# A selective scan with a feed-forward layer: the step times u through PSUM, and the carried state saved by another engine

**Profiler page.** The page is one execution under the profiler, slowest core; times in us unless marked ns, Lnnn a source line. Parts: engine busy times, 40 slices in busy tenths (PEclk is TensorE's granted clock), DMA queues, the critical chain, the costliest instruction groups (busy, mean ns, idle before and its releaser), DMA issues.

```text
span 951.0 us, 12539 instructions
## 1 busy us (share of the span) xinstructions
PE 723.0 (76%) x3968; PEld 549.1 (58%) x3968; DVE 715.0 (75%) x1027; ACT 452.2 (48%) x1012; POOL 630.5 (66%) x374
## 2 busy tenths in 40 slices
PE   2402202698799888899799779888899868999997
PEld 2201102587557664778367655777377727876883
DVE  4599879978797779967996989877996797831220
ACT  5556824764456535663376335653576244301100
POOL 4477899777777668778676977777776868730000
PEclk8555555799889999999899999999999979999999
DMA  8686575596547753595459554775378545941420
GB/s 330 207 292 189 174 251 145 132 274 192 142 91 228 231 167 89 164 300 184 101 135 273 177 144 114 223 254 167 89 198 232 161 129 154 266 136 50 150 90 22
DMA packets 59796, 167.50 MB, mean 176 GB/s; under 512 B 6976, under 2 KB 7360, under 8 KB 59728
## 3 DMA queue, kind: packets, MB, share of 16 engines
q1 hardware_dynamic: 33808, 72.28, 22.7%
q10 hardware_dynamic: 17856, 65.02, 19.6%
q0 software_dynamic: 8064, 29.36, 17.2%
HBM read 124.43 MB, written 12.85 MB: 144 GB/s over the span
## 4 chain that ended last, share of the span: by engine, by line
PE 41%; DVE 27%; issue 13%; ACT 11%; POOL 3%; DMA 3%; SPq 1%; ACTq 1%; DVEq 1%; POOLq 0%
PE ps L463 26%; PE ps L443 11%; DVE st L913 6%; DVE st L894 5%; DVE st L908 4%; ACT ps_da L604 3%; DVE ps_du L879 2%; ACT gate L535 2%; DVE ps L859 2%; DVE gu L963 1%; PE ps L410 1%; DMA low_parts<-gu 1%; DMA brow<-bc_rows 1%; POOL st L747 1%; PE ps L388 1%
## 5 line engine op out<-in xcount | busy, mean ns | idle before, releaser
L747 POOL TENSOR_TENSOR st<-st,crow 128x1024 f32<-128x1024 f32 x128 | 317.2, 2515 | 163.0 <-ACT carry L611 88.2
L463 PE MATMUL ps<-xhigh,whigh 128*128 128x256 f32 x1024 | 322.4, 315 | 48.7 <-DVE gu L963 37.7
L604 ACT ACTIVATE ps_da<-delta,decay 128x255 f32<-128x255 f32 (+1 forms) x512 | 221.2, 468 | 251.4 <-DVE st L913 130.8
L463 PE MATMUL ps<-xhigh,wlow 128*128 128x256 f32 x1024 | 294.2, 287 | 0.0
L463 PE MATMUL ps<-xlow,whigh 128*128 128x256 f32 x1024 | 293.7, 287 | 0.0
L443 PE MATMUL ps<-wd,gu 128*128 128x512 f32 x512 | 249.5, 620 | 24.7 <-DVE x L969 23.0
L463 PEld LDWEIGHTS ps<-xhigh,whigh 128*128 128x128 f32 x1024 | 198.5, 194 | 77.9 <-issue 40.7
L463 PEld LDWEIGHTS ps<-xlow,whigh 128*128 128x128 f32 x1024 | 199.5, 195 | 14.2 <-issue 14.1
L463 PEld LDWEIGHTS ps<-xhigh,wlow 128*128 128x128 f32 x1024 | 198.6, 194 | 0.0
L913 DVE TENSOR_TENSOR_SCAN st<-ps_da,carry,st 128x256 f32<-128x256 f32 x256 | 174.9, 732 | 2.7 <-DVE st L894 2.2
L443 PEld LDWEIGHTS ps<-wd,gu 128*128 128x128 f32 x512 | 94.9, 200 | 118.6 <-issue 99.1
(11 more groups left out here) (73 smaller groups left out, 546.8 us busy)
## 6 DMA issues: line engine op xcount, KB each, us to landing
wlow<-low_parts ACTq DMA_DIRECT2D x124, 512.0 KB, 4.2
acc<-st POOLq DMA_DIRECT2D x56, 512.0 KB, 6.0
brow<-bc_rows SPq DMA_DIRECT2D x64, 256.0 KB, 4.3
crow<-bc_rows SPq DMA_DIRECT2D x64, 256.0 KB, 3.4
gu<-in_w_gu SPq DMA_DIRECT2D x10, 512.0 KB, 5.8
low_parts<-gu SPq DMA_DIRECT2D x10, 512.0 KB, 5.1
xch<-in_x SPq DMA_DIRECT2D x4, 1024.0 KB, 8.0
wd<-in_w_down SPq DMA_DIRECT2D x8, 512.0 KB, 5.8
```

The lines of the kernel that those rows point to most:

```text
L463: mm = nc.tensor.matmul(bank[:, i * L:(i + 1) * L], weights, data[:, k, :], start=(k == 0 and m == 0), stop=(k == DT - 1 and m == 2))
L604: a = nc.scalar.activation(ps_da[i][:, e, 1 - h:], delta[h][:, et, 1 - h:], ACT.Exp, scale=decay[:, et, n:n + 1])
L747: nc.gpsimd.tensor_tensor(s[:], s[:], crow[n // 2 % 2][:, n % 2:n % 2 + 1, :].broadcast_to([P, ET, L]), ALU.mult).then_inc(scaled, 1)
```

**Starting point.**

- median of three runs: 952.22 us
- the profiled execution's own time: 952.83 us
- its span in the profile: 951.0 us
- busy: TensorE / VectorE: 723.0 us (76%) / 715.0 us (75%)
- busy: ScalarE / GpSimd: 452.2 us (48%) / 630.5 us (66%)
- chain that ended last: PE / DVE / ACT / POOL: 41% / 27% / 11% / 3%
- mean granted TensorE clock: 0.886

**Computes.**

```python
# per batch; 512 channels, 16 states per channel
u     = silu(conv(in_proj_w @ ctx) + conv_b)
delta = softplus(dt_proj_w @ dt_lo + dt_proj_b)      # the "step"
def step(state, xs):
    d_t, B_t, C_t, u_t = xs
    dA = exp(d_t[..., None] * A)
    state = state * dA + (d_t * u_t)[..., None] * B_t[:, None, :]
    return state, einsum('ben,bn->be', state, C_t)
y = (scan(step) + D * u) * silu(layernorm(x))
x = x + y
x = x + (silu(ln(x) @ w_gate.T) * (ln(x) @ w_up.T)) @ w_down.T
```

**Change tried.** ScalarE writes half of `delta` into the PSUM tile `ps_du`, and VectorE multiplies that tile by `u2` in place. The last columns of the even halves are copied to `carry` by GpSimd, as a product with a tile of ones, ahead of its own scaling of the same buffer; ScalarE's copy of them is gone. The tile of ones adds one memset, so the counts on `consts_made` rise by one (not shown).

```diff
+        ones = sb("ones", [P, ET, 1])
...
+            def copy_step(u, h):
+
+                wait(act, input_ready, NST * u)
+                act.wait_ge(delta_ready, u + 1)
+                nc.scalar.activation(ps_du[:], delta[h][:], ACT.Copy, scale=0.5).then_inc(step_copied, 1)
+
...
-            def save(u, b, n):
-
-                act.wait_ge(scanned, 2 * (NST * u + n + 1))
-                nc.scalar.activation(carry[:, :, n:n + 1], st[n % SBUFS][:, :, L - 1:L], ACT.Copy).then_inc(saved, 1)
...
             soften_more(0)
+            copy_step(0, 0)
             decays(0, 0, 0)
...
                     elif prepares and n == NST - 1:
+                        copy_step(u + 1, 1 - h)
                         decays(u + 1, 1 - h, 0)
-                    if scans and h == 0:
-                        save(u, b, n)
...
                 pool.wait_ge(scanned, 2 * (NST * u + n + 1))
+                s = st[n % SBUFS]
                 if h == 0:
-
+                    nc.gpsimd.tensor_tensor(carry[:, :, n:n + 1], s[:, :, L - 1:L], ones[:], ALU.mult).then_inc(saved, 1)
                     pool.wait_ge(saved, NST * b + n + 1)
-                s = st[n % SBUFS]
...
             def times_u(u, h):
 
-                dve.wait_ge(delta_ready, u + 1)
-                nc.vector.scalar_tensor_tensor(ps_du[:], delta[h][:], 0.5, u2[:], ALU.mult, ALU.mult).then_inc(du_ready, 1)
+                dve.wait_ge(step_copied, u + 1)
+                nc.vector.tensor_tensor(ps_du[:], ps_du[:], u2[:], ALU.mult).then_inc(du_ready, 1)
```

More of the change, by code:

```diff
@@ L176, in build @@
         du_ready = sem("du_ready")
+        step_copied = sem("step_copied")
         stats_step = sem("stats_step")
@@ L472, in _ @@
             project_dt(0, 1)
-            pe.wait_ge(consts_made, 4)
+            pe.wait_ge(consts_made, 5)
             def unit(b, h, inside):
@@ L788, in _ @@
             pool.memset(epsilon[:], EPS).then_inc(consts_made, 1)
+            pool.memset(ones[:], 1.0).then_inc(consts_made, 1)
             pool.memset(ident[:], 0.0).then_inc(consts_made, 1)
-            pool.wait_ge(consts_made, 3)
+            pool.wait_ge(consts_made, 4)
             pool.affine_select(out=ident[:], in_=ident[:], compare_op=ALU.not_equal, fill=1.0, base=0,
```

**Predicted.** VectorE was taken to set the pace, its step multiply holding up the next unit. Three transitions at about 5 us, three at 2.1, perhaps 1 for the first, less 1 for the exposed copy, gave 21 us: 931 us, range 924 to 941.

**Outcome.** New time over old: 0.9728, so faster.

| | kernel before | kernel after |
|---|---|---|
| median | 952.73 us (4 runs) | 926.94 us (4 runs, 925.57 to 928.81) |
| ratio, 95% interval | | 0.9728 (0.9700 to 0.9756) |
| span in the profile | 951.0 us | 923.7 us |
| VectorE / GpSimd / ScalarE busy | 715.0 / 630.5 / 452.2 us | 685.8 / 644.3 / 452.3 us |
| mean granted TensorE clock | 0.886 | 0.887 |

The account below looks back on a forecast made before the run.

Parts of the forecast that it names:

- The multiply waits for GpSimd because both inputs lie in SBUF: VectorE's end-of-unit multiply by u: eight take 34.0 us, 4254 ns each; about 1.2 us each expected from PSUM.
- The copy into PSUM takes 4.5 us off each even-to-odd multiply and 2.1 us off the others: Step multiply between units: three even-to-odd transitions gain 4.5 us each from it, three odd-to-even ones about 2.1 each.
- the prediction had about 1: Start of the kernel: the first copy by ScalarE lies exposed and costs about 1 us.
- With its own save GpSimd reaches delta earlier, worth some 0.5 us per transition: Even-to-odd transitions: GpSimd's scaling no longer waits for ScalarE's save, some 0.5 us of waiting gained at each of three.
- the 0.2 to 0.5 us estimated: GpSimd's save of the last columns: estimated cost 0.2 to 0.5 us in each of 64 places, out of idle time.
- the 88.2 us of GpSimd's waiting: Kernel before: waits of GpSimd's scaling for ScalarE's save sum to 88.2 us, one of them 7.15 us.
- The copy is hidden where ScalarE finds delta early; TensorE moves up with VectorE: Transitions: ScalarE's 1.06 us copy mostly hidden; nearly all of 21 us kept because TensorE stood idle behind the multiply.

**Why the prediction was right in its time and wrong in its cause.**

**The time.** The forecast was 931 us (924 to 941) and faster; measured were 926.94 us, ratio 0.9728. The total was right. It was composed of the wrong parts, and that they came to nearly the same sum is luck.

**The main cause.** It is the save of the last columns, moved from ScalarE to GpSimd: with it alone the kernel takes 927.55 us, ratio 0.9730, all of the gain. The larger part, 15.0 us, came with the instruction itself: with GpSimd making the save but still waiting for a copy on ScalarE, the ratio was already 0.9843. What that instruction changes is read from the traces. VectorE's multiply has both inputs in SBUF. Before, it began 0.4 us after the first of two scalings of GpSimd that ran 5.04 us without a gap, waited for both, and took 5.74 us. With a small save and a wait for it ahead of each scaling the multiply begins before the scaling and takes 1.23 us.

From VectorE's arrival at the multiply to its next instruction, the last three even-to-odd transitions took 6.6, 6.1 and 5.9 us before, and 2.4, 6.7 and 1.8 us in that run: 7.8 us in all. The middle one gains nothing, because VectorE then stands 5.00 us with no releaser shown; before, TensorE and ScalarE stood there for 3.90 and 4.28 us while VectorE was in the long multiply. At the first such transition the multiply also fell from 5.66 to 1.23 us, but VectorE then waited 6.27 us for the row of B. The splits of the weights in the first unit, VectorE instructions that also have two SBUF inputs, fell from 14.4 to 10.7 us. TensorE, which had stood 4.54 us near 330, stood 0.39 us; its mean granted clock in the next 24 matmuls was 1.00 and not 0.65 (in part at 1.2 GHz), and they took 3.11 and not 4.54 us. How these make up the 15.0 us wasn't isolated, and no run put a bare wait in place of the save, so this reading rests on the order of events.

The rest of the gain is GpSimd's wait for ScalarE (6.8 us) and ScalarE's 64 copies of 0.19 us (4.0 us), each uncertain by some 3 us.

**The multiply waits for GpSimd because both inputs lie in SBUF.** Right. A plain product from SBUF took 3.32 us behind a scaling of GpSimd, just as the three-input form did, and from PSUM both took 1.23 us. By the page "SBUF — State Buffer" of the Trainium skill, section "Who interferes with whom", a VectorE instruction with two SBUF inputs contends with a GpSimd instruction that reads SBUF. By its section "SBUF: two separate sides", whichever starts first has the shared pair for the whole instruction. With one GpSimd instruction the traces agree, both ways round: 3.32 us for VectorE behind one scaling, and 3.27 instead of 2.4 us for GpSimd's scaling behind VectorE. With two, the multiply stood ready at 325.61, the second scaling began at 327.56, and the multiply still waited for it.

**The copy into PSUM takes 4.5 us off each even-to-odd multiply and 2.1 us off the others.** This is the step that failed. The copy alone does shorten all of them, but brings only 10 us (943.11 us, ratio 0.9892): `delta` is still late, so the copy lies open and VectorE waits 1.3 to 1.7 us for it, and at the transition near 530 nothing is gained. On top of the save it brings 0.2 us, which is within the uncertainty. With the save alone the even-to-odd multiplies were already at 1.23 us. The three odd-to-even ones give 2.1 us each in duration, 6.3 us in all. Of this 1.2 us goes at the start, where the first multiply begins 1.2 us later behind the exposed copy (the prediction had about 1); the profiled spans differ by 2.6 us (926.3 and 923.7). Where the other 2.5 us go wasn't isolated.

**With its own save GpSimd reaches delta earlier, worth some 0.5 us per transition.** The mechanism was right: `delta` ended 7 us ahead of VectorE where it had been late. The term was too small. Taking GpSimd's wait away alone gave 6.8 us, from 937.92 to 931.12 us, and I had left ScalarE's relief out altogether (4.0 us). The save cost GpSimd 0.38 us on average, within the 0.2 to 0.5 us estimated. Much of the 88.2 us of GpSimd's waiting was indeed worth nothing.

**The copy is hidden where ScalarE finds delta early; TensorE moves up with VectorE.** Right. In the kernel after, VectorE waits for the copy only at the first two of the eight multiplies. The multiply has left the chain, and TensorE's waits for the feed-forward product of VectorE (`gu`) went from 37.7 to 25.1 us.

**What to carry to other kernels.**

Where VectorE has an instruction with two SBUF inputs beside a busy GpSimd, look at what GpSimd runs next: its duration is that of the GpSimd instructions it sits out, and two in a row with no wait between them cost double. When a change has two parts, time each alone: here both remove the same blocked multiplies, and their gains of 10 and 26 us don't add. A move of a small instruction is priced by its wait, by the engine it leaves and by what it puts between two long ones; only the first is in a table of waits.

**What the runs showed of the hardware.**

Two scalings of GpSimd, the second begun 0.35 us before the first had ended, kept VectorE's multiply of two SBUF inputs out for both: it took 5.74 us. Where GpSimd waits for its own earlier instruction, VectorE gets its turn, though the gap is only 0.08 us: the multiply took 3.32 us behind one scaling, and GpSimd's sum behind the multiply 3.26 us, not 2.4.

GpSimd's save of 128x4 elements took 0.2 us by itself (median 208 ns), and up to 1.12 us. In the kernel after, that longest one began at 93.94, 0.16 us after a split of VectorE with two SBUF inputs, and ended with it at 95.0. So a small instruction of GpSimd can take as long as the VectorE instruction that it waits for.
